# A nine-layer image model in one kernel: the memory lookup staggered over three pairs of tiles, and wider products in the patch embedding

**Profile.** The page is one execution under the profiler, slowest core; times in us unless marked ns, Lnnn a source line. Parts: engine busy times, 40 slices in busy tenths (PEclk is TensorE's granted clock), DMA queues, the critical chain, the costliest instruction groups (busy, mean ns, idle before and its releaser), DMA issues.

```text
span 775.7 us, 11622 instructions
## 1 busy us (share of the span) xinstructions
PE 622.8 (80%) x4479; PEld 466.7 (60%) x4479; DVE 430.2 (55%) x999; ACT 231.3 (30%) x507; POOL 165.7 (21%) x243
## 2 busy tenths in 40 slices
PE   6989778899999965777779789887777755897586
PEld 5977655456666652544578678775555543554375
DVE  0167653112112246888865787556755546878866
ACT  1343332122222102542542244233221232433332
POOL 2020124300000047553511322022110003312310
PEclk9999967999999987886989999899788876989889
DMA  9970032401111159010000000000000000000001
GB/s 289 403 323 1 2 133 90 131 27 41 49 48 41 41 161 295 9 28 0 1 1 1 1 3 3 2 2 1 1 0 1 0 0 1 1 1 1 0 9 35
DMA packets 28422, 42.17 MB, mean 54 GB/s; under 512 B 6849, under 2 KB 24145, under 8 KB 27090
## 3 DMA queue, kind: packets, MB, share of 16 engines
q1 hardware_dynamic: 26834, 37.26, 13.9%
q0 software_dynamic: 1536, 4.20, 1.7%
HBM read 33.30 MB, written 8.14 MB: 53 GB/s over the span
## 4 chain that ended last, share of the span: by engine, by line
PE 58%; DVE 27%; ACT 5%; issue 5%; POOL 4%; DMA 1%; SPq 0%; DVEq 0%; ACTq 0%; POOLq 0%
PE ps L1014 9%; PE ps L1035 5%; PE ps L1832 4%; PE ps L578 3%; PE ps L974 3%; PE ps L1631 2%; DVE arena L1671 2%; PE ps L2023 2%; PE ps L739 2%; PE ps L488 2%; PE ps L2009 2%; PE ps L980 2%; PE ps L473 2%; DVE stat L377 2%; PE ps L1819 2%
## 5 line engine op out<-in xcount | busy, mean ns | idle before, releaser
L387 POOL TENSOR_TENSOR rstd<-meanvar,eps 128x1 f32<-128x1 f32 x64 | 12.1, 190 | 299.9 <-DVE meanvar L382 299.9
L1014 PE MATMUL ps<-experts,xT 128*128 x160 | 72.2, 594 | 2.4 <-ACT xT L1076 2.4
L1165 DVE TENSOR_TENSOR on<-on,ps 128x512 f32<-128x512 f32 x20 | 13.8, 689 | 75.2 <-ACT on L1082 75.2
L433 ACT COPY xT<-ps 128x256 f32<-128x256 f32 x48 | 16.1, 374 | 119.5 <-PE ps L428 119.5
L428 PE MATMUL ps<-w_ident,xn 128*128 128x128 f32 x112 | 21.4, 311 | 36.0 <-DVE xn L396 35.8
L1014 PEld LDWEIGHTS ps<-experts,xT 128*128 128x128 f32 x160 | 30.2, 190 | 32.6 <-issue 31.7
L1200 POOL DMA_INDIRECT experts<-y_slots,slot_out x16 | 15.5, 969 | 132.5 <-DMA y_slots<-y 128.2
L428 PEld LDWEIGHTS ps<-w_ident,xn 128*128 128x128 f32 x112 | 13.6, 154 | 48.5 <-issue 40.7
L1035 PE MATMUL ps<-experts,oT 128*128 x160 | 38.1, 381 | 1.0 <-DVE y L1172 1.0
L1082 ACT ACTIVATE on<-ps 128x512 f32<-128x512 f32 x20 | 11.9, 597 | 88.0 <-PE ps L1014 88.0
L390 POOL TENSOR_TENSOR rstd<-rstd,half_power 128x1 f32<-128x1 f32 x64 | 36.0, 563 | 5.0
(11 more groups left out here) (278 smaller groups left out, 1439.4 us busy)
## 6 DMA issues: line engine op xcount, KB each, us to landing
experts<-in_moe_up SPq DMA_DIRECT2D x8, 1024.0 KB, 13.6
experts<-in_moe_down SPq DMA_DIRECT2D x8, 512.0 KB, 15.1
x_slots<-padded SPq DMA_DIRECT2D x1, 2560.0 KB, 12.7
arena<-x_slots SPq DMA_DIRECT2D x20, 128.0 KB, 2.2
y_slots<-y SPq DMA_DIRECT2D x20, 128.0 KB, 1.7
arena<-in_patches SPq DMA_DIRECT2D x1, 2304.0 KB, 11.5
experts<-in_q_w SPq DMA_DIRECT2D x2, 1024.0 KB, 6.2
common<-in_moe_up SPq DMA_DIRECT2D x1, 1024.0 KB, 13.1
```

The source lines that it names most:

```text
L1014: mm = pe.matmul(ps[half_of(g), 4 + 2 * (i % 2) + side, 0:FF], xgT[:, i % 2, c, half_of(g)], by_expert[:, owners[i * SIDES + g], at:at + F ...
```

**Old kernel.**

| what | value |
|---|---|
| timed runs | 776.5, 778.92, 779.23 us |
| profiled execution, its own time | 777.49 us |
| its span | 775.7 us |
| mean granted TensorE clock | 0.891 |
| TensorE busy | 622.8 us (80%) |
| VectorE busy | 430.2 us (55%) |
| ScalarE busy | 231.3 us (30%) |
| chain that ended last, by engine | TensorE 58%, VectorE 27%, ScalarE 5%, issue 5%, GpSimd 4% |

**Task.**

```python
# first stage
h = silu(einsum('blk,kd->bld', patches, W1) + b1)      # 768 -> 256
h = einsum('bld,de->ble', h, W2) + b2                  # 256 -> 256
...
# memory stage
query = einsum('bsh,dh->bsd', hidden, q_proj_w)        # 256 -> 128
rq = einsum('bsd,rd->bsr', query, router_w)            # 128 -> 48
rk = einsum('nd,rd->nr', aux_keys, router_w)
scores = einsum('bsr,nr->bsn', rq, rk) / sqrt(48) + reliability_mask    # 1024 slots
top_scores, top_idx = top_k(scores, 8)
variance = ((hidden - mean) ** 2).mean(-1)
log_var = log1p(variance)
normalized_var = log_var / (log_var.mean() + 1e-06)    # mean over all tokens
h1 = gelu(einsum('bsh,fh->bsf', hidden, unc_w1) + unc_b1)
learned = einsum('bsf,of->bso', h1, unc_w2) + unc_b2
uncertainty = clip(normalized_var * 0.5 + sigmoid(learned) * 2.5, 0, 5)
gate = sigmoid(gate_w1 * uncertainty + gate_bias)
agg = einsum('bsk,bskh->bsh', softmax(top_scores), aux_values[top_idx])
out = hidden + gate * agg
```

**Patch.** In the embedding the patches lie by input chunk instead of by tile. Weights and the patches of four tiles come in three pieces of two chunks each, and every product takes the 392 columns of four tiles (24 products in all instead of 96); the hidden values of all tiles are kept, and the sixteen products of the second layer follow at the end. The weights of the big stage are now loaded ahead of the constants.

The memory stage runs steps over three pairs of tiles: `a` is normed and projected, `b` gets its scores and its eight largest, `c` has its weights transposed and multiplied by the values. The scores of `b` are issued after the transposes of `c` and before its value product, which now writes another bank. The variance of the normed rows is taken from the norm's own variance and power instead of new statistics. The transposes of the last pair follow the mean of the log variance, and its value product is issued in the first step of the rope stage's program, with the gate worked out beside it. In the lines, conv and rope stages several semaphores of the same role become one shared one, and rope's first projection waits for the memory stage's last read.

Added and kept lines of the core of the diff:

```diff
+            patches = cut.take([P, PC, TILES, P])
+            cut.at = arena_words - DC * TILES * P
+            hid = cut.take([P, DC, TILES, P])
+            GROUP, HALVES = 2, 2
+            PART = TILES // HALVES
+            chunk_in = [sem(f"tok_chunk{g}") for g in range(PC // GROUP)]
+            patches_in, hid_clear = sem("patches_in"), sem("tok_hid_clear")
+            u_psum, hid_ready, y_psum, y_out = sem("tok_u"), sem("tok_hid"), sem("tok_y"), sem("tok_y_out")
+
+            def u_bank(half, m):
+                return ps[:, 4 * half + m, 0:HALF]
+
+            def y_bank(t):
+                return ps[:, 4 * (t // PART) + t % 2, 0:D]
 
             def sync(sp):
 
+                for g, signal in enumerate(chunk_in):
+                    ks = slice(g * GROUP, (g + 1) * GROUP)
+                    sp.dma_start(w1t[:, ks], chunked("tok_w1")[:, ks]).then_inc(signal, 16)
+                    sp.dma_start(patches[:, ks, 0:PART], a["patches"][:, ks, 0:PART]).then_inc(signal, 16)
                 load_group(sp, "tokens")
+                sp.dma_start(patches[:, :, PART:], a["patches"][:, :, PART:]).then_inc(patches_in, 16)
                 load_group(sp, "tokens_out")
+                for g in ("big", "gate"):
                     load_group(sp, g)
                 sp.wait_ge(zeroed, 6)
...
             def tensor(pe, before):
...
+                def u(half, m, k):
+                    return pe.matmul(u_bank(half, m).rearrange("p (t b s) -> p t b s", t=PART, b=PAIR),
+                                     w1t[:, k, m * P:(m + 1) * P],
+                                     images(patches[:, k, half * PART:(half + 1) * PART]),
+                                     start=(k == 0), stop=(k == PC - 1))
+
+                for k in range(PC):
+                    if k % GROUP == 0:
+                        pe.wait_ge(chunk_in[k // GROUP], 32)
+                    for m in range(DC):
+                        mm = u(0, m, k)
+                        if k == PC - 1:
+                            mm.then_inc(u_psum, 1)
                 pe.wait_ge(patches_in, 16)
+                for m in range(DC):
+                    for k in range(PC):
+                        mm = u(1, m, k)
+                    mm.then_inc(u_psum, 1)
+                need(pe, "tokens_out")
+                for t in range(TILES):
+                    if t % PART == 0:
+                        pe.wait_ge(hid_ready, DC * (t // PART + 1))
+                    if t % PART >= 2:
+                        pe.wait_ge(y_out, t - 1)
+                    for k in range(DC):
+                        mm = pe.matmul(y_bank(t), hid[:, k, t], w2t[:, k], start=(k == 0), stop=(k == DC - 1))
+                    mm.then_inc(y_psum, 1)
...
+            def pipeline(steps, before):
+
+                through(zip_longest(before, steps(0, None, None)))
+                through(steps(1, 0, None))
+                for i in range(STEPS - 2):
+                    through(steps(i + 2, i + 1, i))
+                through(steps(None, STEPS - 1, STEPS - 2))
+
+            LAST = STEPS - 1
...
+                def turn_weights(c, l):
+                    pe.wait_ge(e["w"], done(c, l))
+                    for k in range(SC):
+                        mm = pe.transpose(bank(l, 2 + k // 4)[:, (k % 4) * P:(k % 4 + 1) * P],
+                                          scores[:, l, k * P:(k + 1) * P], ident[:])
+                    mm.then_inc(e["wT_psum"], 1)
+
+                def find(c, l):
+                    pe.wait_ge(e["wT_lo"], done(c, l))
+                    pe.wait_ge(e["wT_hi"], done(c, l))
+                    pe.wait_ge(room["room"], room.done(c, l))
+                    for k in range(SC):
+                        mm = pe.matmul(bank(l, 1)[:, 0:D], wT[:, l, k], mvv[:, k], start=(k == 0), stop=(k == SC - 1))
+                    mm.then_inc(e["found_psum"], 1)
+
+                def steps(a, b, c):
+                    if a == 0:
+                        for k in range(2):
+                            mm = pe.matmul(bank(0, k)[0:RDP], mrw[:], mkt[:, k * 512:(k + 1) * 512], start=True, stop=True)
+                        mm.then_inc(e["rk_psum"], 1)
+                        pe.wait_ge(e["rk"], 1)
+                    for l in lanes(c):
+                        turn_weights(c, l)
+                    for l in lanes(b):
+                        pe.wait_ge(e["rq"], after(b))
+                        if c is None:
+                            pe.wait_ge(room["room"], room.done(0, l))
+                        else:
+                            pe.wait_ge(e["wT_lo"], done(c, l))
+                            pe.wait_ge(e["wT_hi"], done(c, l))
                         for k in range(2):
                             mm = pe.matmul(bank(l, 2 + k), rqT[0:RDP + 1, l], rkT[:, k * 512:(k + 1) * 512],
                                            start=True, stop=True)
                         mm.then_inc(e["scores"], 1)
+                    for l in lanes(c):
+                        find(c, l)
+                    for _ in range(5):
+                        yield
+                    for l in lanes(a):
+                        norm_turn(pe, s, a, l)
+                    yield
+                    yield
+                    if a is not None:
+                        pe.wait_ge(s["xT"], s.done(a, LANES - 1))
+                        for k in range(DC):
+                            mm = pe.matmul(all_images(bank(0, 0)[:, 0:LANES * VALID]), mqp[:, k], both_lanes(xT[:, :, k]),
+                                           start=(k == 0), stop=(k == DC - 1))
                         mm.then_inc(e["q_psum"], 1)
+                        for l in lanes(a):
+                            for k in range(DC):
+                                mm = pe.matmul(bank(1, 0)[:, 256 + l * UNC:256 + (l + 1) * UNC], xT[:, l, k], uw1[:, k],
+                                               start=(k == 0), stop=(k == DC - 1))
+                        mm.then_inc(e["unc_psum"], 1)
+                    yield
+                    if a is not None:
+                        pe.wait_ge(e["q"], after(a))
+                        pe.matmul(bank(0, 0)[0:RDP, 256:256 + LANES * VALID], mrw[:], qT.rearrange("p l t -> p (l t)"),
                                   start=True, stop=True).then_inc(e["rq_psum"], 1)
+
+                pipeline(steps, before)
                 pe.wait_ge(e["logvar"], 1)
+                pe.matmul(bank(0, 0)[:, 0:TILES], counted[:], flat(logvar), start=True, stop=True).then_inc(e["mean"], 1)
+                for l in range(LANES):
+                    turn_weights(LAST, l)
+
+                def rest_of():
+                    for l in range(LANES):
+                        find(LAST, l)
+                    yield
+
+                return rest_of()
 
...
+                def keep_weights(c, l):
+                    dve.wait_ge(e["wT_psum"], done(c, l))
+                    nc.vector.tensor_copy(wT[:, l, 4:8], bank(l, 3).rearrange("p (c t) -> p c t", c=4)
+                                          ).then_inc(e["wT_hi"], 1)
+
+                def take(c, l):
+                    dve.wait_ge(e["found_psum"], done(c, l))
+                    t = total[:, c % 2, l:l + 1]
+                    second.link(nc.vector.reciprocal(t, t))
+                    nc.vector.tensor_scalar(found[:, tile_of(c, l)], bank(l, 1)[:, 0:D], t, None,
+                                            ALU.mult).then_inc(room["room"], 1)
+
+                def vary(a):
+
+                    for l in lanes(a):
+                        first.add(nc.vector.scalar_tensor_tensor(
+                            out=logvar[:, tile_of(a, l)], in0=meanvar[:, l, 1:2], scalar=rstd[:, l, 1:2],
+                            in1=rstd[:, l, 1:2], op0=ALU.mult, op1=ALU.mult))
+
+                def steps(a, b, c):
+                    if a == 0:
+                        norm_stats(dve, s, first, a)
+                    for l in lanes(c):
+                        keep_weights(c, l)
+                    yield
+                    for l in lanes(b):
+                        dve.wait_ge(e["scores"], done(b, l))
                         scored = banks(l, 2, 2).rearrange("p g n -> p (g n)")
 
                         nc.vector.memset(spare_late[:, l:l + 1], 0.0)
...
                         second.add(nc.vector.tensor_scalar(lowest[:, l:l + 1], top[:, l, 0:1], -1.0, None, ALU.mult))
                         nc.vector.match_replace(rest[:, l], top[:, l], scored, MASKED).then_inc(e["rest"], 1)
                     yield
+                    if a == 0:
+                        for l in lanes(a):
+                            norm_apply(dve, s, a, l)
+                        vary(a)
+                        first.wait(early.n)
+                    for l in lanes(b):
+
+                        dve.wait_ge(e["exps"], done(b, l))
                         nc.vector.scalar_tensor_tensor(out=scores[:, l], in0=rest[:, l], scalar=0.5 * MASKED,
```

(150 more changed lines are left out.)

134 lines of the change are left out of this document (38 added, 96 removed).

**After the run.** Faster: a run takes 4.4% less time than it did.

The changed kernel takes 744.63 us, median of 4 runs (742.78 to 745.55), against 779.08 us for the kernel before, median of 4 (776.5 to 779.27). The ratio is 0.9562 with a 95% interval of 0.9535 to 0.9590, so 34.5 us are gone. The profiled execution took 744.22 us, with a span of 742.4 us; before it was 775.7 us, so the two traces differ by 33.3 us.

A forecast was written before the change was run, and what follows sets the result against it. It took TensorE to bound the embedding's products and the memory stage's full steps. The memory stage's 24 to 25 us and the embedding's about 7 sum to about 32 us off 778.9: 747 us, range 738 to 758.

The forecast's parts named there:

- Full steps: Memory stage, two full rounds: each falls to TensorE's own 17.07 us plus about 1, 18 us; about 8 us go.
- First step: Memory stage's first round, having neither transposes nor value product: 12.2 us instead of 21.86, so 9.6 us go.
- The end: Memory stage's end: last transposes and value product go beside the gate's 14.30 us stretch; 7 of 9.6 us counted.
- The embedding: First stage: products bound by TensorE get wider and start sooner, second layer stays; about 7 us less.
- The start: Embedding: with its first piece half as large as the first round's wait, TensorE starts about 2.5 us sooner.
- the products: Embedding's first layer: 24 products of 392 columns take 19.4 us including the slow start, 4.8 us less.
- The way to the other side: Memory steps stay at 22 us in VectorE's order, late first piece eats embedding's gain: near 785 us; slower: chance 0.02.
- the slow start: Embedding's first products: the same slow start as before, 2.9 us, on top of 16.5 us.

**Why the prediction was right, and where its terms were off.**

The measured 744.63 us lies in the forecast range of 738 to 758, 2.4 us under the 747 that was named.

**The main cause** is the order of the scores. When the next pair's scores are issued ahead of the value product, VectorE's search of the eight largest lies beside a product of 7.1 us on TensorE. In the kernel before, TensorE had 2.10 us of work in the 5.20 us of that search, and VectorE was busy for only 3.00 of the product's 7.20 us; in the changed kernel it is busy for 6.52 of 7.10. With that one order undone, and all else of the change left in, the kernel took 768.80 us instead of 744.63, and the stretch from the first scores to rope's first projection took 102.0 us, against 77.4 in the changed kernel and 103.6 in the kernel before. Of the 24.6 us between these two stretches, 14.2 lie in the two full steps and 9.6 in the last step with the gate. The three-phase program without this order returns next to nothing, 1.5 us against the kernel that has only the new embedding (770.29 us). How much of the gain needs each of its other parts (the product's own bank, the third pair in flight, the dropped statistics) was not run apart.

**Full steps, forecast 18 us each, 8 us for two.** The step that failed in size is "falls to TensorE's own work, 17.07 us, plus about 1 us". They took 16.77 and 17.07 us, and 11.0 us went; 1.1 of these went because the second of the old rounds had taken 22.98 us and not the 21.86 that was taken for every round. The 17.07 us of TensorE's work had been read from a round with a granted clock of 0.84. In the new steps the clock was 0.92 and 1.00 and the same work took 16.25 and 15.26 us. TensorE's work is not a constant of the kernel: part of the old round ran at the lower clock, right behind the wait that the search caused:

```profile
575.59 1.97 PE L1808 MATMUL ps<-experts,xT 128*128 128x64 f32 x8 [4.79 <-ACT xT L433]
```

Over the 6.1 us from there on (575.50 to 581.60) the granted clock was 0.65. With the old order put back the projections and transposes of a step ran at 0.50 and took 7.75 us instead of 4.15. The Trainium skill, in "TensorE: Matmul & The Clock Gate", section "HAM oscillation — how this bites in real kernels", describes this pattern for waits on DMA: a wait between groups of products lets the clock fall, and the next group starts slow. The trace agrees, with VectorE's search, and ScalarE's work behind it, in the place of the DMA: with the old order put back a wait of 5.06 us, then 0.50.

**First step, forecast 12.2 us and a gain of 9.6.** It took 15.13 us, at a granted clock of 0.53. The forecast had taken an old round less its transposes and value product, at the speed that the rest had there; but the scores alone went over 6.40 us instead of the 3.71 of the first old round, and TensorE stood idle for 3.8 us of the step. The new memory stage is not the only one with slow first scores: with the embedding alone, and the old memory stage, they took 5.70 us, behind a wait of 1.37 us where the kernel before waits 1.36. Why the clock is lower there was not tried. The gain was still 8.7 us, because the first round of before had been 23.81 us and not 21.86. Two errors partly cancelled, which is luck.

**The end, forecast 7 us.** 6.5 us went between the last step and rope's first projection. Hiding the gate was the right mechanism: with the gate worked out after the product, the kernel took 754.80 us, 10.2 us more. What was missing is rope's first projection, which takes 3.71 us instead of 5.99 in the chain of waits. In the kernel before, TensorE had waited 12.62 us shortly ahead of it, and the granted clock over it was 0.59; now the longest wait shortly ahead is 1.66 us, and it is 1.00. That is 2.3 of the 3.1 us that rope and mix give.

**The embedding, forecast 7 us.** The traces show 8.2 us at the stage's end, and the kernel with this part alone was 7.45 us faster (770.29 against 777.74). The start came 2.3 us sooner (forecast 2.5), and the products took 5.5 us less in the changed kernel (forecast 4.8) and 6.7 less with the embedding alone. The groups of the first layer on the page of the kernel before show TensorE filled by its products and its weight loads:

```profile
L578 PE MATMUL ps<-arena,experts 128*128 (+1 forms) x192 | 24.7, 293 | 7.6 <-DMA arena<-in_patches 7.6
...
L578 PEld LDWEIGHTS ps<-arena,experts 128*128 128x128 f32 x192 | 24.6, 211 | 7.8 <-issue 7.6
```

192 loads filled 24.6 of 24.7 us, and the products filled them too, so the rows do not say which of the two binds. By width, in the kernel before, an instruction took 105 ns at 64 columns (0.84 us for 8 in the big stage), 111 ns at 98 (5.33 us for 48 in the embedding) and 223 ns at 256 (7.14 us for 32 in the memory stage). So from 64 to 98 columns the time hardly grows, and a wider product costs less a column; that the loads hold the narrow ones up is likely and not shown. After, 48 loads lie in 18.73 us of products. The Trainium skill says in "TensorE: Matmul & The Clock Gate", section "Back-to-back issue gap", that the spacing in a stream of loads and products is set by both; the trace agrees as far as that flat part from 64 to 98 columns goes. Wider products against the earlier start were not run apart, nor were the shared semaphores and the earlier load of the big stage's weights, which are in both kernels with the new embedding.

**What was not counted.** The stages from big to conv took 2.4 us more, though they are the same instructions: TensorE was busy for 400.64 us instead of 397.53, at a granted clock of 0.90 instead of 0.91. With the embedding alone the same stretch was 476.97 us, 2.1 more than before, so by one trace each the loss comes with the embedding; but there TensorE was busy for 398.13 us at 0.91, so the clock is not all of it, and the cause stays open. The joint with conv grew by 1.8 us; with the embedding alone it was 28.38 us, as before (28.45), so this comes with the new memory stage; the granted clock there is 0.83 instead of 0.88. Together these 4.2 us of loss nearly cancel the 3.1 that rope and mix give and that the forecast had not counted either. That they cancel is luck.

**The way to the other side** that the forecast named was that steps stay at 22 us because VectorE's fixed order makes copies and projections wait, near 785 us in all. With the order of the scores left as it was, steps that long did come, 24.0 us each, but from TensorE's order and not VectorE's, and the kernel took 768.80 us. With the new order VectorE's 12.9 us of work fit beside TensorE's 15 to 16.

**What to carry to other kernels.**

When two engines take turns on one tile, issue the next tile's input for the idle engine ahead of the busy engine's long product, and check that one order by itself: here it was worth 24 us, and the pipeline around it 1.5 without it. Price a step that becomes bound by TensorE from rows at the clock it will have then, since filling its waits can shorten its own instructions too (17.07 us of work at 0.84 became 15.26 at 1.00). Work that needs a mean over all tiles can hide under the last tile's product, as long as the next stage's first tiles need only what is already done; here that was worth 10.2 us.

**What was not expected of the hardware.**

The embedding's first products are slow in a way that the clock column doesn't show. TensorE's weight loads in the changed kernel's timeline:

```profile
9.39 0.34 PEld L586 LDWEIGHTS ps<-arena,experts 128*128 128x128 f32 x1 [0.32 <-issue]
10.04 0.34 PEld L586 LDWEIGHTS ps<-arena,experts 128*128 128x128 f32 x1 [0.32 <-issue]
10.70 6.45 PEld L586 LDWEIGHTS ps<-arena,experts 128*128 128x128 f32 x20 [0.32 <-issue]
```

They are 0.65 us apart up to 10.70 us and then 0.32 (6.45 us for 20), yet the granted clock reads 1.00 over the stretch from 5.31 to 15.60 us:

```profile
core 0: us, PE busy (x) PEld busy (x) DVE busy (x) ACT busy (x) POOL busy (x), PEclk, DMA share, GB/s
5.31:15.60 10.29, 10.29 (x23) 5.69 (x24) 0.00 (x0) 0.02 (x1) 2.37 (x8) 1.00 1.01 349
```

The nine loads ahead of 10.70 us began over 5.39 us and at the later spacing would have taken 2.9, so the slow start is worth some 2.5 us; the forecast had carried over 2.9 from the first round of before. With the embedding alone the loads are 0.65 us apart only up to 8.38 us, and the same products take 17.52 us instead of 18.73. So the slow start differs between two kernels with the same embedding, and the clock column alone would have hidden it.
